# Second linear attention of a perceiver stack: the four works of a step in the order output, products, grams, projection

## The chip, the cores and the metric

One core of a Trainium2 chip runs the whole program in one launch. The metric is the device time of one execution in microseconds, lower is better. Engines are named as in the profile: PE (TensorE, with PEld for its weight loads), DVE (VectorE), ACT (ScalarE), POOL (GpSimd), SP (SyncE).

## The reference, cut to what matters

Two layers, each a cross attention, a self attention and a feed-forward part. The change touches the self attention of the second layer, which has no softmax: a row of scores is divided by its length. It works on 32 sequences of 64 tokens with 16 heads of 8.

```python
def _L1_attn_ref(x, w_qkv, w_out, b_out, norm_g, norm_b):       # x: 32 x 64 x 128
    qkv = jnp.einsum('bnm,om->bno', x, w_qkv).reshape(b, n, 3, h, d)
    q, k, v = [jnp.transpose(qkv[:, :, i], (0, 2, 1, 3)) for i in range(3)]
    dots = jnp.einsum('bhid,bhjd->bhij', q, k)
    norm = jnp.sqrt(jnp.sum(dots * dots, axis=-1, keepdims=True))
    attn = dots / jnp.maximum(norm, EPS) * norm_g + norm_b
    out = jnp.einsum('bhij,bhjd->bhid', attn, v)
    out = jnp.transpose(out, (0, 2, 1, 3)).reshape(b, n, dim)
    return jnp.einsum('bnm,om->bno', out, w_out) + b_out

x = x + _L1_attn_ref(_layernorm(x, axis=-1), ...)
x = x + _L1_ffn_ref(_layernorm(x, axis=-1), ...)                # the next stage
```

## The kernel before

`program` (L2504) runs five parts one after the other, each in a block of its own: all engines end a block before any of them begins the next. The part in question is `linear_attention_1` (L783), the first half of the last part; `moe_top1` (L1021) follows it.

The 2048 tokens are held as 16 tiles of 128 tokens, in NG = 4 groups of GT = 4 tiles. Without a softmax the scores need not be formed: the kernel makes the grams k'k and k'v of each sequence, masks them to the own head, and multiplies q by both. A group goes through four works:

- **project(g)**: PE turns the normed tokens (`turn`, L858) into a bank of the scalar lane, ACT copies them to `xnT` (L938), PE waits for that copy (L865) and multiplies each of the four tiles by `wqkv` (L869) into the vector lane; DVE copies each result to `qkv` (L955).
- **grams(g)**: PE waits until DVE has copied the four `qkv` tiles of the group (L873), turns q (L858), which ACT copies to `qT` (L939), and fills four banks with grams (L881); DVE masks each (L961) into `gram`.
- **products(g)**: PE waits for the masks and for `qT` (L888, L889) and fills four banks (L894 with q, L898 with ones); DVE copies each to `y` (L967). Then DVE runs a chain in which each instruction waits for the one before: L969, L970, L972; ACT takes the root (L930, `products` of ACT at L928, which waits for DVE at L929); L974, L975, L976, L978, L982, L984, which frees `att` of the group.
- **output(g)**: PE waits for `att` (L904), turns it (L858), ACT copies to `attT` (L933), PE waits for that copy (L906) and makes the residual and the output projection in one bank (L911, L913); ACT copies it to `x_tok` (L936).

A lane (L498) has two banks: PE may fill a bank only when the copy two fills back has emptied it. PE, DVE and ACT each run their instructions in the order in which `skewed` (L827) lists the works, so a wait of one of them holds up all that the engine has behind it. With seven values of `g`, `skewed` gives, per engine, P for project, G for grams, R for products, O for output, with the group's number: P0 / P1 G0 / P2 G1 R0 / P3 G2 R1 O0 / G3 R2 O1 / R3 O2 / O3. DVE has nothing in an output; ACT has the root alone in products. Before the loop DVE norms all groups (`Norm.vector`, L119). SP loads the constants ahead of it and POOL adds the bias row to the residual (L848); neither takes part in the loop.

Of the kernel before, what the change touches and what calls it, by code (L numbers as in the profile page):

```python
# [782 lines left out]
def linear_attention_1(nc, io, x_tok, ident, moe_sems):  # L783
# [5 lines left out]
    with ExitStack() as stack:  # L789
# [37 lines left out]
        def skewed(project, grams, products, output):  # L827

            for g in range(NG + 3):
                for step, work in enumerate((project, grams, products, output)):  # L830
                    if 0 <= g - step < NG:
                        work(g - step)

# [17 lines left out]
        def _(pe):  # L851
# [51 lines left out]
            def output(g):  # L903
# [12 lines left out]
                s(fill)  # L916

            skewed(project, grams, products, output)

        @block.scalar  # L920
        def _(act):
            take = Take(act, sl)
            for _ in range(sl.banks):
                act.activation(scratch[:, 0:1], ident[:, 0:1], ACT.Copy).then_inc(sl.free, 1)
                act.wait_ge(sl.free, _ + 1)
            nm.scalar(act)

            def products(g):  # L928
                act.wait_ge(square_ready, g + 1)  # L929
                act.activation(length[:, :], square[:, :], ACT.Sqrt).then_inc(length_ready, 1)  # L930

            def output(g):
                take(lambda bank: act.activation(attT[:, :], bank, ACT.Copy))  # L933
                if g == 0:
                    act.wait_ge(xb_ready, 1)
                take(lambda bank: act.activation(x_tok[:, tiles(g), :], bank.rearrange("p (c d) -> p c d", c=GT), ACT.Copy))  # L936

            skewed(lambda g: take(lambda bank: act.activation(xnT[:, tokens(g)], bank, ACT.Copy)),  # L938
                   lambda g: take(lambda bank: act.activation(qT[:, g % 2, :], bank, ACT.Copy)), products, output)  # L939

        @block.vector
        def _(dve):
# [22 lines left out]
            def products(g):  # L965
# [19 lines left out]
                dve.wait_ge(att_ready, g + 1)  # L985

            skewed(project, grams, products, lambda g: None)


# [1610 lines left out]
```

## Time and profile before

| | us |
|---|---|
| median of 3 runs | 1765.41 |
| lowest, highest | 1754.26, 1769.01 |
| the profiled execution | 1764.97 |
| its span, first to last instruction | 1763.1 |
| first and last instruction of the part in question | 1560.97 to 1646.68 |

The profile is of one execution. The span leaves out what lies around the first and the last instruction, here 1.87 us. Times in a timeline count from the span's start. The granted clock (PEclk) of a window is 1.00 when TensorE ran at 2.4 GHz all through it and 0.50 at 1.2 GHz.

### The profile page before, as it was taken

To read this page: it belongs to the slowest core of one execution; us is meant where nothing else is said; L and a number is where in the kernel's file an instruction comes from. 1 tells how busy PE (TensorE), PEld (TensorE's weight loads), DVE (VectorE), ACT (ScalarE), POOL (GpSimd) and SP (SyncE) were. 2 spreads that over 40 slices of the span, in tenths; PEclk is the share of its full clock that TensorE was granted. 3 is DMA by queue.
4 is the path that set the end of the run, shared out by engine and by line. 5 is a ranking of instruction groups with operands and counts; after the bars stand their busy time and mean duration, and the time that the engine had idled before them with its cause. 6 is when DMAs were issued, how large, how long until landed. Compare 5 with 4: busy or idle time off the path is not lost. (4 is left out here: it accounts for less than half of the span.)

```text
span 1763.1 us, 55813 instructions
## 1 busy us (share of the span) xinstructions
PE 1496.4 (85%) x23195; PEld 1046.8 (59%) x23195; DVE 1185.6 (67%) x3860; ACT 780.4 (44%) x1079; POOL 519.8 (29%) x344
## 2 busy tenths in 40 slices
PE   5887786988776679999999999999999999967537
PEld 3555454655544257676767676666667676744437
DVE  4555564666645668878888787888887878566513
ACT  2333212235432245565656565656555556611214
POOL 0001000004320344444535353535353444110044
PEclk9999886998768889999999999999999999989669
DMA  8897002000001421212222221213131212000275
GB/s 293 301 351 281 14 1 67 0 1 1 1 1 38 167 95 63 96 67 93 76 83 90 69 95 64 101 59 103 56 105 59 101 63 73 3 10 1 75 270 181
DMA packets 62821, 161.66 MB, mean 92 GB/s; under 512 B 12914, under 2 KB 33045, under 8 KB 62240
## 3 DMA queue, kind: packets, MB, share of 16 engines
q1 hardware_dynamic: 61088, 155.23, 25.0%
q8 instruction: 170, 2.79, 0.7%
q0 software_dynamic: 1504, 3.17, 0.5%
q14 instruction: 59, 0.48, 0.1%
HBM read 112.80 MB, written 6.66 MB: 68 GB/s over the span
## 5 line engine op out<-in xcount | busy, mean ns | idle before, releaser
L2366 ACT ACTIVATE xa_prob<-xa_ps_e,xa_key_fill 128x1024 f32<-128x1024 f32 (+1 forms) x416 | 458.4, 1113 | 366.8 <-PE xa_ps_e L2243 364.8
L2403 DVE CUSTOM_DVE_ANT_0 xa_junk<-xa_ps_s,xa_fill_row 128x512 f32<-128x512 f32 x768 | 490.4, 688 | 71.9 <-PE xa_ps_s L2205 34.4
L2243 PEld LDWEIGHTS xa_ps_e<-xa_qb,xa_keys 64*128 64x128 bf16 x9984 | 289.5, 95 | 115.1 <-issue 51.7
L2243 PE MATMUL xa_ps_e<-xa_qb,xa_keys 64*128 64x128 bf16 x9984 | 349.4, 217 | 8.9 <-DVE xa_qb L2427 8.3
L2256 PE MATMUL xa_ps_o<-xa_prob,xa_vals 128*32 128x192 f32 (+1 forms) x3328 | 203.9, 333 | 0.5 <-ACT xa_prob L2366 0.4
L2205 PE MATMUL xa_ps_s<-xa_keys,xa_qb_top 64*128 64x512 bf16 x768 | 147.9, 382 | 22.5 <-DVE xa_tops L2403 11.5
L2120 POOL TENSOR_TENSOR xa_k_rest<-xa_kf,xa_k_part 128x1601 f32<-128x1601 f32 x32 | 103.6, 3237 | 181.5 <-ACT xa_k_part L2342 181.5
L2184 PE MATMUL xa_ps_s<-xa_ctxT,xa_wkT 128*128 128x512 f32 (+1 forms) x256 | 123.7, 572 | 22.0 <-DMA xa_ctxT<-in_ctxT 21.6
L2150 POOL TENSOR_SCALAR xa_fill_row<-xa_mask_row 128x1601 f32<-128x1601 uint8 x32 | 48.9, 1529 | 309.2 <-DVE xa_top_parts L2420 298.8
L2389 DVE SCALAR_TENSOR_TENSOR xa_kf<-xa_ps_s,xa_bk,xa_mask_row 128x512 f32<-128x512 f32 (+1 forms) x128 | 80.7, 632 | 69.4 <-PE xa_ps_s L2184 69.2
L2190 PE MATMUL xa_ps_s<-xa_wvT,xa_ctxT 128*128 128x128 f32 (+1 forms) x832 | 124.6, 289 | 0.0
L2259 PEld LDWEIGHTS xa_ps_o<-xa_prob,xa_vals 128*32 128x32 f32 (+1 forms) x3328 | 108.3, 110 | 26.8
L2259 PE MATMUL xa_ps_o<-xa_prob,xa_vals 128*32 128x64 f32 (+1 forms) x3328 | 122.7, 219 | 0.0
L2190 PEld LDWEIGHTS xa_ps_s<-xa_wvT,xa_ctxT 128*128 128x128 f32 (+1 forms) x832 | 99.0, 187 | 22.3 <-DVE xa_vals L2438 8.4
L2125 POOL TENSOR_TENSOR xa_k_part<-xa_k_rest,xa_k_part 128x1601 bf16<-128x1601 f32 x32 | 104.0, 3251 | 22.9 <-issue 14.7
L2256 PEld LDWEIGHTS xa_ps_o<-xa_prob,xa_vals 128*32 128x32 f32 (+1 forms) x3328 | 70.9, 109 | 47.5 <-issue 31.7
L443 ACT ACTIVATE xa_prob<-xa_ps_s,xa_shift 128x512 f32<-128x512 f32 x64 | 37.2, 593 | 96.3 <-DVE xa_shift L474 96.3
L2437 DVE COPY xa_vals<-xa_ps_s 128x384 f32<-128x384 f32 (+1 forms) x128 | 61.3, 479 | 24.0 <-PE xa_ps_s L2190 21.9
L2184 PEld LDWEIGHTS xa_ps_s<-xa_ctxT,xa_wkT 128*128 128x128 f32 x256 | 40.6, 195 | 45.3 <-issue 20.2
L325 PE MATMUL xa_ps_s<-xa_ctxT,xa_fold 128*64 128x512 f32 (+1 forms) x256 | 51.6, 548 | 18.4 <-DMA xa_ctxT<-in_ctxT_by_chunk 13.9
L2205 PEld LDWEIGHTS xa_ps_s<-xa_keys,xa_qb_top 64*128 64x128 bf16 x768 | 37.3, 94 | 50.2 <-DVE xa_tops L2403 44.2
L2403 DVE DVE_READ_ACCUMULATOR2_ANT xa_tops<- 128x1 f32 x768 | 63.7, 83 | 0.0
(355 smaller groups left out, 2267.9 us busy)
## 6 DMA issues: line engine op xcount, KB each, us to landing
xa_keys<-xa_k_part SPq DMA_DIRECT2D x384, 100.1 KB, 2.5
xa_ctxT<-in_ctxT_by_chunk SPq DMA_DIRECT2D x16, 1601.0 KB, 9.7
xa_ctxT<-in_ctxT SPq DMA_DIRECT2D x32, 800.5 KB, 4.9
xa_ctx<-in_ctx SPq DMA_DIRECT2D x32, 768.0 KB
moe_weights<-in_L_ffn_w SPq DMA_DIRECT2D x23, 578.0 KB, 5.7
xa_mask_row<-in_mask_row SPq DMA_DIRECT2D x32, 200.1 KB, 5.2
xa_vals<-in_vals_row SPq DMA_DIRECT2D x2, 1664.0 KB, 12.8
moe_sorted_x<-moe_empty_row SPq DMA_DIRECT2D x1, 2967.0 KB
```

The source lines that it names most:

```text
L2120: pool.tensor_tensor(k_rest[:, :], kf[:, :], k_part[0][:, :], ALU.subtract).then_inc(rest_ready, 1)
L2125: pool.tensor_tensor(k_part[2][:, :], k_rest[:, :], k_part[1][:, :], ALU.subtract).then_inc(part_ready[2], 1)
L2184: pe.matmul(out[:, 0:w], wk[:, :], ctxT[x % 2][:, c:c + w], start=True, stop=True).then_inc(s_full, 1)
L2190: last = pe.matmul(out[0:r, (j % 4) * D:(j % 4 + 1) * D], ctxT[x % 2][:, j * P:j * P + r], wv[:, :], start=True, stop=True)
L2205: pe.matmul(ps_s[:, (k + t) % BANKS, 0:w], flat(qb_top[x % 2][rows, a, :, :]), keys[x % 3][rows, a, c:c + w], start=True, stop=True).then_ ...
L2243: last = pe.matmul(ps_e[0:r, k % 2, t, a * P:(a + 1) * P], keys[b % 3][rows, a, j * P:j * P + r], flat(qb[b % 2][i][rows, a, :, :]), start ...
L2256: pe.matmul(ps_o[32 * k:32 * k + 32, 0:3 * S], vals[b % 2][0:r, j, k, :], p[0:r, 3 * S * k:3 * S * (k + 1)], start=(j == 0), stop=(j == NC ...
L2259: last = pe.matmul(ps_o[32 * k:32 * k + 32, 3 * S:4 * S], vals[b % 2][0:r, j, 4 + k, :], p[0:r, (A_HEADS + k) * S:(A_HEADS + k + 1) * S], ...
L2366: act.activation(prob[u % 3][0:r, :], flat(ps_e[0:r, k % 2, :, :]), ACT.Exp, bias=key_fill[0:r, b, j:j + 1], scale=SCALE).then_inc(e_free, 1)
L2389: dve.scalar_tensor_tensor(out=kf[:, c:c + w], in0=src[:, 0:w], scalar=bk[:, 0:1], in1=mask_row[x % 2][:, c:c + w], op0=ALU.add, op1=ALU.m ...
L2403: dve.tensor_tensor_reduce(spare[:, 0:w], src[:, 0:w], fill_row[:, c:c + w], 1.0, -3.0e38, ALU.add, ALU.max, tops[:, PAIRS * t + a, piece: ...
L2437: dve.tensor_copy(dst[:, :, 0:4, 0:3 * HD], src[:, :, 0:cut].rearrange("p j (k d) -> p j k d", k=4))
```

## The change

The works of a step are run from the last of the list to the first, on every engine. The set of works in a step stays the same: P0 / G0 P1 / R0 G1 P2 / O0 R1 G2 P3 / O1 R2 G3 / O2 R3 / O3. No instruction is added or removed, and no buffer changes.

```diff
@@ linear_attention_1 @@
         def skewed(project, grams, products, output):
 
             for g in range(NG + 3):
-                for step, work in enumerate((project, grams, products, output)):
+                for step, work in reversed([*enumerate((project, grams, products, output))]):
                     if 0 <= g - step < NG:
                         work(g - step)
```

## Rows read from the trace of the kernel before

**Rows 1.** The page's head.

```profile
span 1763.1 us, 55813 instructions
```

**Rows 2.** Groups by line, window 1560:1647: busy, mean ns | idle before, releasers.

```profile
L869 PE MATMUL la_vector_lane<-la_wqkv,la_xnT 128*128 128x384 f32 x32 | 14.0, 571 | 9.3 <-ACT la_xnT L938 7.5 <-DVE la_qkv L955 1.8
...
L911 PE MATMUL la_scalar_lane<-la_xb,all_ident 128*128 128x512 f32 x8 | 6.4, 894 | 8.3 <-ACT la_attT L933 8.3
```

**Rows 3.** Timeline of PE: start, us, line, out<-in, xcount [idle before <-releaser].

```profile
1583.68 0.66 PE L858 MATMUL la_scalar_lane<-all_ident,la_xn 128*128 128x128 f32 x4
1585.02 3.12 PE L869 MATMUL la_vector_lane<-la_wqkv,la_xnT 128*128 128x384 f32 x8 [0.69 <-ACT la_xnT L938]
1587.98 0.60 PE L858 MATMUL la_scalar_lane<-all_ident,la_qkv 128*128 128x128 f32 x4
1588.51 3.90 PE L881 MATMUL la_vector_lane<-la_qkv 64*128 64x256 f32 x16
1592.42 0.65 PE L894 MATMUL la_vector_lane<-la_gram,la_qT 128*64 128x256 f32 x4
...
1596.22 0.66 PE L858 MATMUL la_scalar_lane<-all_ident,la_xn 128*128 128x128 f32 x4
1599.39 1.56 PE L869 MATMUL la_vector_lane<-la_wqkv,la_xnT 128*128 128x384 f32 x4 [2.52 <-ACT la_xnT L938]
...
1615.57 2.08 PE L911 MATMUL la_scalar_lane<-la_xb,all_ident 128*128 128x512 f32 x2 [2.52 <-ACT la_attT L933]
...
1618.88 0.60 PE L858 MATMUL la_scalar_lane<-all_ident,la_qkv 128*128 128x128 f32 x4
...
1623.39 0.65 PE L894 MATMUL la_vector_lane<-la_gram,la_qT 128*64 128x256 f32 x4
...
1630.36 1.13 PE L911 MATMUL la_scalar_lane<-la_xb,all_ident 128*128 128x512 f32 x2 [2.52 <-ACT la_attT L933]
...
1632.31 0.65 PE L894 MATMUL la_vector_lane<-la_gram,la_qT 128*64 128x256 f32 x4
...
1644.02 1.13 PE L911 MATMUL la_scalar_lane<-la_xb,all_ident 128*128 128x512 f32 x2 [0.74 <-ACT la_attT L933]
```

**Rows 4.** Timeline of DVE, same columns.

```profile
1574.63 1.20 DVE L955 COPY la_qkv<-la_vector_lane 128x384 f32<-128x384 f32 x2 [0.48 <-PE la_vector_lane L869]
...
1587.53 1.20 DVE L955 COPY la_qkv<-la_vector_lane 128x384 f32<-128x384 f32 x2 [0.36 <-PE la_vector_lane L869]
...
1596.34 0.56 DVE L967 COPY la_y<-la_vector_lane 128x384 f32<-128x384 f32 x1 [0.39 <-PE la_vector_lane L898]
1596.93 0.69 DVE L969 TENSOR_TENSOR la_prod<-la_qkv,la_y 128x512 f32<-128x512 f32 x1
...
1601.42 0.69 DVE L984 TENSOR_TENSOR la_att<-la_att,la_prod 128x512 f32<-128x512 f32 x1
...
1620.65 1.49 DVE L961 TENSOR_TENSOR la_gram<-la_vector_lane,la_own 128x512 f32<-128x512 f32 x2 [2.36 <-PE la_vector_lane L881]
```

**Rows 5.** Timeline of ACT and of SP's queue, same columns.

```profile
1598.60 0.26 ACT L930 ACTIVATE la_length<-la_square 128x64 f32<-128x64 f32 x1 [9.39 <-DVE la_square L972]
1598.76 0.58 ACT L938 ACTIVATE la_xnT<-la_scalar_lane 128x512 f32<-128x512 f32 x1
...
1646.08 0.60 ACT L936 ACTIVATE all_x_tok<-la_scalar_lane 128x512 f32<-128x512 f32 x1 [2.11 <-PE la_scalar_lane L913]
1646.94 0.33 SPq L1087 DMA_DIRECT2D moe_gate<-in_L_ffn_gate_wT  x1
```

**Rows 6.** Windows: length, busy of PE, PEld, DVE, ACT, POOL (x instructions), PEclk, DMA, GB/s.

```profile
1599.00:1603.00 4.00, 1.80 (x5) 0.92 (x6) 3.79 (x8) 0.34 (x1) 0.00 (x0) 1.00 0.00 0
...
1615.00:1617.00 2.00, 1.43 (x2) 0.84 (x3) 1.80 (x5) 0.52 (x2) 0.00 (x0) 0.54 0.00 0
...
1630.00:1634.00 4.00, 3.64 (x24) 2.10 (x26) 3.46 (x7) 0.91 (x2) 0.00 (x0) 1.00 0.00 0
...
1638.00:1642.00 4.00, 2.72 (x6) 1.69 (x7) 3.47 (x8) 0.74 (x2) 0.00 (x0) 0.63 0.01 4
```

## The prediction, made before the changed kernel was run

> **What bounds the stage now.** I read the page's head first: the part in question is 86 us of a span of 1763.1 us [rows 1], so only some per cent are at stake. Then the groups by line in that part, to see what PE waits for; then the timelines of PE, DVE and ACT side by side, because in each of them a wait holds up what stands behind it; last the clock of PE by windows. Letters are those of the section on the kernel: P, G, R, O for project, grams, products, output, with the group's number.
>
> In the loop PE is the engine that mostly works, and its own waits are for ACT before L869 (7.5 us) and before L911 (8.3 us), and for DVE before L869 (1.8 us) [rows 2]. The PE timeline shows two kinds of the ACT wait. The plain one is 0.69 us: the turned bank has to be copied before PE goes on. The long one is 2.52 us [rows 3]. Its cause stands in the ACT timeline: the copy at 1598.76 came right behind the root L930 at 1598.60, and that had waited for DVE's squares [rows 5]. After every R, ACT holds the root ahead of the next copy, and the root waits for DVE's chain. That chain is the second thing to see: from the end of the last y copy (1596.34 + 0.56 = 1596.90) to the end of L984 (1601.42 + 0.69 = 1602.11) DVE spends 5.21 us [rows 4], and nothing can be taken from the vector lane during it.
>
> So what matters is what PE has at hand behind each R. Before it is P3 behind R0, and an O behind R1, R2 and R3. An O takes nothing from DVE: it uses the scalar lane alone. The chain of R3 too runs beside O2.
>
> **The price of each work, unhindered, from start to the start of the next on PE** [rows 3]:
>
> - P: 1583.68 to 1585.02 is 1.34, to 1587.98 another 2.96, sum 4.30 us.
> - G: 1587.98 to 1592.42, 4.44 us, of which 0.53 is the turning (to 1588.51).
> - R: 1592.42 to 1596.22, 3.80 us.
> - O: turning and copy as in P, 1.34; the output projection at the full clock 1630.36 to 1632.31, 1.95; sum 3.29 us. Behind the last L911 the copy to x_tok ends after 1646.68 - 1644.02 = 2.66 us [rows 3, 5].
>
> **What the change moves.** Nothing is added or removed, no DMA is issued in another place, and POOL and SP have no part in the loop. Behind R0, R1, R2 there is now a G, and O2 comes ahead of R3, which leaves nothing between R3 and O3.
>
> What goes: behind each root the next ACT copy is qT, for which PE does not wait until the next R. So the long ACT wait shrinks to the plain one at P3, O0, O1 and O2: 4 x (2.52 - 0.69) = 7.3 us. The 1.8 us wait of P3 for DVE goes, since P now follows G and not R. The masks of a group are done long before its R.
>
> What comes: G behind R needs DVE. PE can turn q and fill two banks; the third must wait until DVE has masked the first, and that stands behind the chain. In the trace of before, G3 met DVE with both banks full: the first mask began at 1620.65 [rows 4] and PE had finished G3 at 1623.39 [rows 3], 2.74 us on. I take that for each of the three.
>
> **The new timetable**, 0.04 us put in for a handover between engines. P0 is as before; DVE ends its copies at 1574.63 + 1.20 = 1575.83 [rows 4].
>
> 1. G0 must now wait for that copy: 1575.87, + 4.44 = 1580.31.
> 2. P1 to 1584.61. R0 needs a bank that P1's third copy frees: that copy ends 2.51 + 0.60 behind L869 (1587.53 - 1585.02, then half of 1.20) [rows 3, 4], at 1584.76, so R0 starts at 1584.80 and ends at 1588.60.
> 3. The last y copy ends 0.68 behind R's end (1596.90 - 1596.22), the chain 5.21 later: 1594.49. G1 turns at 1588.60 and has its two banks full at 1591.08 (0.53 + half of 3.90). First mask 1594.53, G1 done 1597.27. Unhindered it would be 1593.04: 4.23 us lost.
> 4. P2 to 1601.57, O0 to 1604.86, R1 to 1608.66; chain to 1614.55; G2 done 1617.33. The cycle is 20.06 us.
> 5. P3, O1, R2 the same, and G3 done one cycle on: 1637.39. O2 to 1640.68, R3 to 1644.48.
> 6. Chain of R3 to 1650.37, and nothing beside it: 5.9 us in which PE has no work. O3 turns at 1650.41, L911 at 1651.75, x_tok ready at 1654.41.
>
> Before that was 1646.68 [rows 5]. So the order alone costs 7.7 us: the 7.3 and 1.8 are given back and more, by 3 x 4.23 for the grams and 5.9 at the end. The next part cannot take any of it: SP issues its first DMA at 1646.94 [rows 5], behind the end of the block, so all of the next part moves.
>
> **The clock.** PE stands still for 2.52 us four times before. Behind two of these gaps the granted clock stays 1.00 (1599 to 1603, 1630 to 1634), behind two it is 0.54 and 0.63 [rows 6], the 1.2 GHz level for part of it. What it costs is in the timeline: the output projection of O0 took 1618.88 - 1615.57 = 3.31 us at the lower level, that of O1 1.95 [rows 3], so 1.36 us. The new timetable has three gaps of 4.1 us (1591.08 to 1595.26, as the mask takes 0.69) and one of 5.9 us. No row has this exact case. Bounds: nothing, if the clock holds as behind half of the 2.52 us gaps; and 5.7 us a gap, if all up to the end of the next P (1.95 of G, 0.60 of turning, 3.12 of L869) took twice as long. I take 1.4 for each of the four, since the 1.36 was read behind a gap of the same kind and these gaps are longer: 5.6 us. The two losses of before are already in the 1646.68.
>
> The Trainium skill, "TensorE: Matmul & The Clock Gate", Part 1, says that the clock gate falls back to half rate on idling and that the point at which it does so drifts from run to run. By it all four longer gaps would pay, which is the same 5.6; by the share of two in four that the rows show it would be 2.8 and the sum 2.8 lower.
>
> **Sum**: 7.7 + 5.6 = 13.3 us on the profiled execution's 1764.97 gives 1778.3 us. That execution lies 0.44 below the median of the runs shown, so I give 1778.3 for the median too.
>
> **Rivals.**
>
> - *The clock holds* behind the new gaps: 1764.97 + 7.7 = 1772.7 us. For it: two of four gaps in the rows. Against it: the new gaps are 1.6 times as long or more. Chance 0.18.
> - *The clock stays low longer*, into P, about 3 us for each of the three grams gaps and 2 at the end: 7.7 + 11 gives 1783.7; at the upper bound, 7.7 + 3 x 5.7 + 2, 1791.8 us. For it: PE has a further pause of 0.69 us in each P behind the gap. Against it: O0 and O2 had their clock back within their 3.3 us. Chance 0.20.
> - *No change*: gap for gap, one wait takes the place of another, 1765 us. For it: PE loses about 12 us to waits before, most of it to the same chain. Against it: the trade comes out even only if the end were free, and R3's chain has nothing beside it by construction. Chance 0.08.
> - *Faster*: the exposed chain is the one mechanism. If DVE were done by the time G's two banks are full, three gaps of 4.23 and most of the 5.9 vanish and the gains stand: 1764.97 - 7.3 - 1.8 - 1.4 (a clock loss less) = 1754.5 us. It decides where the chain is 3.3 us shorter than 5.21, since 13.3 is four times that. All its instructions and their order are the same, so against it speaks everything in the rows. Chance 0.04.
>
> My forecast has 0.50.
>
> **How the numbers follow.** The range reaches from just above no change to the lower part of the upper bound, 1767 to 1788. A measurement of this kernel tells about 1% from no change, so 17.7 us. Slower by over 1% needs more than 1783.1: most of the second rival and a tail of the forecast, 0.22. Faster by over 1% needs less than 1747.8, beyond the one rival: 0.02. Within 1%: 0.76.
>
> **What would show it.** The part should end about 13 us later from its start. Before L881 PE should wait three times about 4.1 us for DVE's masks (L961), at the third bank. The waits before L869 and L911 should all be near 0.7 us at the full clock. Before O3's turning there should be about 5.9 us of idle PE, ended by L984. The clock should be at its lower level behind each of the four. The other parts should stay as they are. It would be wrong if G's third bank did not wait for the chain, if the last gap was filled, or if the clock, rather than the order, made most of the difference.

## The result, and the profile after

| | before | after |
|---|---|---|
| median | 1763.78 us (6 runs) | 1787.1 us (6 runs, 1784.24 to 1792.83) |
| the profiled execution, its span | 1764.97, 1763.1 | 1787.22, 1785.4 |
| the part: first L104 to end of last L936 | 1561.39 to 1646.68, 85.29 | 1561.19 to 1668.38, 107.19 |

The ratio is 1.0145, interval 1.0116 to 1.0173: the change makes the kernel slower. The part grew by 21.9 us of the span's 22.3. By the ratio the time stands at 1.0145 x 1765.41 = 1791.0 us beside the median known at the prediction, which had 1778.3 and a range up to 1788.

Page of the kernel after, its head (span and instructions):

```profile
span 1785.4 us, 55813 instructions
```

Groups by line of the kernel after in the window 1560:1669, with the columns of [rows 2]:

```profile
L881 PE MATMUL la_vector_lane<-la_qkv 64*128 64x256 f32 x64 | 21.2, 487 | 12.3 <-DVE la_gram L961 12.3
L869 PE MATMUL la_vector_lane<-la_wqkv,la_xnT 128*128 128x384 f32 x32 | 17.5, 709 | 5.7 <-ACT la_xnT L938 5.7
...
L911 PE MATMUL la_scalar_lane<-la_xb,all_ident 128*128 128x512 f32 x8 | 6.4, 893 | 2.7 <-ACT la_attT L933 2.7
...
L858 PE MATMUL la_scalar_lane<-all_ident,la_att 128*128 128x128 f32 x16 | 3.4, 353 | 5.9 <-DVE la_att L984 5.9
```

The waits for ACT that [rows 2] show before L911 have shrunk from 8.3 to 2.7 us, the one of L869 for DVE is gone. L881 now waits 12.3 us for the masks and O3's turning 5.9 us for the chain. And L869, the same 32 matmuls, takes 709 ns where it took 571.

Timeline of PE after, from G1 on:

```profile
1588.52 0.66 PE L858 MATMUL la_scalar_lane<-all_ident,la_qkv 128*128 128x128 f32 x4
1589.11 1.99 PE L881 MATMUL la_vector_lane<-la_qkv 64*128 64x256 f32 x8
1595.19 3.78 PE L881 MATMUL la_vector_lane<-la_qkv 64*128 64x256 f32 x8 [4.10 <-DVE la_gram L961]
1598.90 1.11 PE L858 MATMUL la_scalar_lane<-all_ident,la_xn 128*128 128x128 f32 x4
1600.70 4.89 PE L869 MATMUL la_vector_lane<-la_wqkv,la_xnT 128*128 128x384 f32 x8 [0.69 <-ACT la_xnT L938]
1605.42 0.60 PE L858 MATMUL la_scalar_lane<-all_ident,la_att 128*128 128x128 f32 x4
1606.71 1.13 PE L911 MATMUL la_scalar_lane<-la_xb,all_ident 128*128 128x512 f32 x2 [0.69 <-ACT la_attT L933]
...
1619.13 3.78 PE L881 MATMUL la_vector_lane<-la_qkv 64*128 64x256 f32 x8 [4.10 <-DVE la_gram L961]
...
1629.34 0.60 PE L858 MATMUL la_scalar_lane<-all_ident,la_att 128*128 128x128 f32 x4
...
1643.03 3.78 PE L881 MATMUL la_vector_lane<-la_qkv 64*128 64x256 f32 x8 [4.09 <-DVE la_gram L961]
...
1652.25 0.82 PE L894 MATMUL la_vector_lane<-la_gram,la_qT 128*64 128x256 f32 x4
...
1662.16 1.11 PE L858 MATMUL la_scalar_lane<-all_ident,la_att 128*128 128x128 f32 x4 [5.88 <-DVE la_att L984]
```

G's first two banks take 1.99 us, its last two, the same work, 3.78. P2's L869 takes 4.89 us where [rows 3] have 3.12. The windows say why (columns as in [rows 6]):

```profile
1589.00:1594.50 5.50, 2.10 (x10) 1.42 (x8) 4.87 (x11) 0.74 (x2) 0.00 (x0) 1.00 0.00 0
1594.75:1595.00 0.25, 0.00 (x0) 0.00 (x0) 0.25 (x1) 0.00 (x0) 0.00 (x0) 0.50 0.00 0
1595.00:1604.50 9.50, 8.62 (x18) 5.23 (x19) 3.23 (x6) 0.60 (x1) 0.00 (x0) 0.50 0.00 0
1605.00:1618.00 13.00, 9.34 (x60) 5.25 (x58) 7.57 (x15) 1.93 (x4) 0.00 (x0) 1.00 0.00 1
1619.00:1628.50 9.50, 8.69 (x18) 5.29 (x19) 3.17 (x6) 0.60 (x1) 0.00 (x0) 0.50 0.00 0
1643.00:1652.50 9.50, 8.78 (x24) 5.91 (x26) 1.96 (x3) 0.74 (x2) 0.00 (x0) 0.50 0.00 1
1662.00:1669.00 7.00, 4.89 (x14) 3.17 (x14) 0.29 (x4) 1.50 (x4) 0.31 (x1) 0.50 0.01 2
```

Behind every grams gap TensorE ran at 1.2 GHz (0.50) for the whole 9.5 us looked at. G1's gap ended at 1595.19. Up to 1594.50 the clock was still granted in full, from 1594.75 on it was at the lower level, so it fell about half a microsecond before PE went on.

### The profile page after: what moved, and what is told of

Same layout as the page of the kernel before. It is cut to its first block and busy times, and to the rows that moved or that the text cites. A ratio compares the mean times of both kernels' runs of the same rounds, so it can differ in the third digit from the quotient of the medians.

```text
span 1785.4 us, 55813 instructions
## 1 busy us (share of the span) xinstructions
PE 1509.0 (85%) x23195; PEld 1052.4 (59%) x23195; DVE 1184.9 (66%) x3860; ACT 780.6 (44%) x1079; POOL 520.0 (29%) x344
## 5 line engine op out<-in xcount | busy, mean ns | idle before, releaser
L2190 PEld LDWEIGHTS xa_ps_s<-xa_wvT,xa_ctxT 128*128 128x128 f32 (+1 forms) x832 | 99.0, 187 | 22.3 <-DVE xa_vals L2438 8.4
L2437 DVE COPY xa_vals<-xa_ps_s 128x384 f32<-128x384 f32 (+1 forms) x128 | 61.4, 479 | 24.0 <-PE xa_ps_s L2190 21.9
```

Of the source, the lines that this page charges most:

```text
L2190: last = pe.matmul(out[0:r, (j % 4) * D:(j % 4 + 1) * D], ctxT[x % 2][:, j * P:j * P + r], wv[:, :], start=True, stop=True)
L2437: dve.tensor_copy(dst[:, :, 0:4, 0:3 * HD], src[:, :, 0:cut].rearrange("p j (k d) -> p j k d", k=4))
```

## The experiments

Lengths of the part run from the first L104 to the end of the last copy to `x_tok`. That is the number to compare between single executions: what runs ahead of the part shifted its start between 1551 and 1569 us from one execution to another. A helper added to a kernel moves its line numbers; `la_idle` is the bank that nobody reads. Each unread matmul is two entries in a trace, so 14 of them stand there as x28. A kernel without a ratio ran once.

| kernel | part, us | ratio to before, interval |
|---|---|---|
| before | 85.29 | |
| after | 107.19 | 1.0145, 1.0116 to 1.0173 |
| after, gaps filled | 92.80 | 1.0045, 1.0019 to 1.0071 |
| before, waits filled | 83.24 | 0.9991, 0.9962 to 1.002 |
| after, R3 ahead of O2 | 105.32 | |
| the same, gaps filled | 90.40 | |
| after, P's pause filled | 106.01 | |
| after, gaps half filled | 99.17 | |
| order R, O, G, P, copy ahead of the root | 97.14 | |
| after, four vector banks | 89.56 | 1.0033, 1.0005 to 1.0062 |
| before, copy ahead of the root | 91.09 | 1.003, 1.0007 to 1.0054 |
| the same, gaps filled | 81.94 | 0.9995, 0.9974 to 1.0015 |
| before, copy ahead, four banks | 77.65 | 0.9951, 0.9924 to 0.9978 |
| the same, end filled | 76.28 | 0.9946, 0.992 to 0.9971 |

### Order or clock

```diff
+            def keep_busy(n):
+                for _ in range(n):
+                    pe.matmul(idle[:, 0:P], ident[:, :], ident[:, :], start=True, stop=True)
...
+                        if g > 0 and (u, half) == (1, 0):
+                            keep_busy(14)
...
             def output(g):
+                if g == NG - 1:
+                    keep_busy(20)
                 pe.wait_ge(att_ready, g + 1)
```

> The changed kernel with matmuls nobody reads (ident by ident, into a spare PSUM bank): 14 ahead of the third bank of G1, G2 and G3, 20 ahead of the wait of O3. They lie inside the waits of the changed kernel (4.1 and 5.9 us), so order and waits stay. Theory (clock): the order costs the 7.7 us of the timetable and all the rest of the 21.9 us that the part grew is TensorE at 1.2 GHz behind the gaps. Then the clock stays 1.00 through the loop and the part, from its first L104 to the end of its last L936, falls from 107.2 us to about 93, the whole to about 1.005 of before. Rival (order): the waits cost more than the timetable says; the part stays near 107 us and the ratio near 1.0145.

Timeline of PE of this kernel (L889 is the old L881, L863 the old L858, L874 the old L869; L858 is now the unread matmul), then its clock over the rest of the loop:

```profile
1579.03 1.99 PE L889 MATMUL la_vector_lane<-la_qkv 64*128 64x256 f32 x8
1580.95 3.39 PE L858 MATMUL la_idle<-all_ident 128*128 128x128 f32 x28
1585.12 1.99 PE L889 MATMUL la_vector_lane<-la_qkv 64*128 64x256 f32 x8 [0.78 <-DVE la_gram L971]
1587.04 0.66 PE L863 MATMUL la_scalar_lane<-all_ident,la_xn 128*128 128x128 f32 x4
1588.38 3.12 PE L874 MATMUL la_vector_lane<-la_wqkv,la_xnT 128*128 128x384 f32 x8 [0.69 <-ACT la_xnT L948]
1591.34 0.60 PE L863 MATMUL la_scalar_lane<-all_ident,la_att 128*128 128x128 f32 x4
...
1639.91 0.66 PE L863 MATMUL la_scalar_lane<-all_ident,la_att 128*128 128x128 f32 x4 [1.22 <-DVE la_att L994]
```

```profile
1566.00:1644.00 78.00, 68.81 (x423) 45.35 (x421) 44.88 (x80) 9.65 (x19) 0.69 (x1) 1.00 0.00 1
```

The third bank still starts 6.1 us behind the first (1585.12 - 1579.03; 1595.19 - 1589.11 in the kernel after): the wait for DVE is untouched, PE only does useless work in it. With that the clock stays up and the part is 14.4 us shorter, 107.19 to 92.80. So of the 21.9 us the order makes 7.5 and the clock 14.4, when the kernel before is taken with its own two clock losses.

For the kernel before, 8 such matmuls behind the turning in P3, O0, O1 and O2:

> The kernel before with 8 such matmuls (about 2.1 us) in each of the four 2.52 us waits for ACT, in P3, O0, O1 and O2. Clock theory: the two losses of 1.36 us or a little more go, the part falls from 85.3 us to about 82.5. Rival: the matmuls cost as much as they bring, or the waits end later for them: 85.3 us or more.

The part went to 83.24, 2.05 us less; the ratio shows no difference that can be told. It is 0.7 us above the 82.5 expected, as O3 now stands still for 0.75 us until DVE has ended the chain of R3. At the full clock on both sides the order costs 92.80 - 83.24 = 9.6 us, which leaves 12.3 of the 21.9 to the clock.

### The end term

```diff
-                for step, work in reversed([*enumerate((project, grams, products, output))]):
+                order = reversed([*enumerate((project, grams, products, output))]) if g < NG + 1 else enumerate((project, grams, products, output))
+                for step, work in order:
```

> The changed kernel, but step 5 runs R3 ahead of O2, as before the change. Order theory of the end term: O2 (3.3 us, 5.5 at the lower clock) goes under R3's chain, PE's idle time ahead of O3 falls from 5.9 us to under 2.7, and the part becomes 3 to 5 us shorter, 102 to 104 us. If the end term was only clock, the part stays at 107.

Only 1.9 us. Timeline of PE of this kernel, first fill of R3 (L895) and O2's turning (L859):

```profile
1647.44 1.12 PE L895 MATMUL la_vector_lane<-la_gram,la_qT 128*64 128x256 f32 x4 [0.83 <-issue]
...
1653.41 0.66 PE L859 MATMUL la_scalar_lane<-all_ident,la_att 128*128 128x128 f32 x4
...
1660.16 1.06 PE L859 MATMUL la_scalar_lane<-all_ident,la_att 128*128 128x128 f32 x4
```

O3 no longer waits with nothing beside it, but R3 now stands behind G3's gap and runs at 1.2 GHz for three of its four banks: 5.97 us where [rows 3] have 3.80. So I took the clock out of it as well:

> The changed kernel with R3 ahead of O2 and with unread matmuls in the gaps of G1 to G3 (14) and in O2's wait for ACT (8): the end term alone, at the full clock. Order theory: 92.8 us less O2's 3.3 us, so 89.5. Rival: the 1.9 us that R3 ahead of O2 brought without the filling was all that the end term is worth: 91.

90.40, 2.4 us under the 92.80. The missing 0.9 of O2's 3.3 is a wait which O2 had hidden: R3 directly behind G3 stands still for 0.83 us in the row above.

### Why each gap costs 4 us and not 1.4

Two kernels from the one after: 3 unread matmuls in P's pause between turning and L869 (the long gaps stay); and the gaps filled with 8 in place of 14.

```diff
                 turn(lambda c: nm.xn[:, GT * g + c, :])
+                if g >= 2:
+                    keep_busy(3)
```

> The changed kernel with 3 such matmuls in the 0.69 us pause of P2 and P3, while PE waits for ACT's copy; the long gaps stay. Theory: that pause is what keeps the clock low for 9.9 us behind a gap; with it filled the clock comes back earlier, by 3 us or more, and the part is 1.5 us or more shorter for each of P2 and P3. Rival: the low stretch is set at the gap and the pause has no part in it: 9.9 us as before, part 107 us or a little over.

Windows of 16 us around the gaps of G1, G2 and G3, first of the kernel after, then of this one:

```profile
1592.00:1608.00 16.00, 11.44 (x29) 6.88 (x30) 7.20 (x12) 1.19 (x2) 0.00 (x0) 0.68 0.00 0
1616.00:1632.00 16.00, 11.50 (x30) 6.94 (x31) 7.15 (x12) 1.19 (x2) 0.00 (x0) 0.68 0.00 1
1640.00:1656.00 16.00, 12.28 (x52) 7.29 (x54) 6.50 (x11) 1.19 (x2) 0.00 (x0) 0.68 0.00 1
```

```profile
1588.00:1604.00 16.00, 11.60 (x42) 7.96 (x44) 7.70 (x13) 1.36 (x3) 0.00 (x0) 0.79 0.00 0
1611.00:1627.00 16.00, 11.97 (x40) 8.12 (x40) 7.33 (x13) 1.19 (x2) 0.00 (x0) 0.68 0.00 0
1634.50:1650.50 16.00, 12.21 (x44) 7.10 (x46) 6.00 (x10) 1.19 (x2) 0.00 (x0) 0.57 0.00 1
```

Each us at the lower level takes 0.5 off the sum, so a mean of 0.68 over 16 us means 10.2 us there, 0.79 means 6.7 and 0.57 means 13.8. In the kernel after it was 10.2 us behind each gap. With the pause filled it was 6.7 us behind G1, and from the third bank to O0's turning it took 8.94 us (1591.71 to 1600.65) for 10.23. But behind G2, where the pause was filled as well, it was 10.2 us as before, and behind G3, where nothing had changed, 13.8. Over the three gaps the sum is the same in both kernels, and the part gained only 1.2 us. One execution of this kind does not show that the pause keeps the clock low; a run further down speaks against it.

> The changed kernel with 8 unread matmuls in place of 14 in the gaps of G1 to G3, so that some 2.2 us of idle time is left in each, and none ahead of O3. Theory: what costs is the idle time of 4.1 us as a whole; with 2.2 us the clock mostly holds, and the part is 94 to 97 us (93 plus O3's 2.2 and perhaps one loss). Rival: any gap ahead of the third bank costs the same 9.9 us of low clock: 105 us or more.

The part is 99.17, between the two expectations, and the three gaps, alike to 0.01 us, did not all do the same. The third banks in the timeline:

```profile
1598.43 1.99 PE L889 MATMUL la_vector_lane<-la_qkv 64*128 64x256 f32 x8 [2.12 <-DVE la_gram L969]
...
1618.34 3.78 PE L889 MATMUL la_vector_lane<-la_qkv 64*128 64x256 f32 x8 [2.11 <-DVE la_gram L969]
...
1642.55 1.99 PE L889 MATMUL la_vector_lane<-la_qkv 64*128 64x256 f32 x8 [2.11 <-DVE la_gram L969]
```

A gap of 2.1 us lost the clock once in three, as those of 2.52 us did twice in four [rows 6]; the gaps of 4.1 us lost it three times in three in the kernel after, and each time in the other kernels that leave them unfilled. A loss, once there, was as dear as behind 4.1 us: 10.5 us from the third bank to the next turning (1618.34 to 1628.85).

### Fewer waits, more time

Order R, O, G, P on PE and DVE, and on ACT the root between the two copies of an output:

```diff
-                for step, work in reversed([*enumerate((project, grams, products, output))]):
+                for step, work in ((2, products), (3, output), (1, grams), (0, project)):
...
                 take(lambda bank: act.activation(attT[:, :], bank, ACT.Copy))
+                if g + 1 < NG:
+                    root(g + 1)
```

> The changed kernel's pairing of grams behind the last works, but with the output moved behind products: R, O, G, P in a step, and ACT takes the root between the two copies of an output. Order theory: O (3.3 us) and the turning and two banks of G (2.5 us) cover the 5.9 us from R's end to the chain's end, so the gaps of G2 and G3 shrink from 4.1 us to under 0.5 and O2 covers part of R3's; only G1 keeps its 4.1 us and its clock loss of about 4. Part about 88 us (83.7 by the timetable at full clock). Rival: whatever runs behind R, the part stays above 100.

The gaps of G2 and G3 fell to 0.95 us, the wait before O3 to 2.59, as the timetable has it; the part is 97.14 and not 88, because P3 and R3 ran at the lower clock all the same (L869 of P3 took 5.49 us). G3's last two banks, straight behind a gap of only 0.95 us, took 3.77 us in place of 1.99. The kernel before with the same move in ACT's list shows it better:

```diff
+            def project(g):
+                take(lambda bank: act.activation(xnT[:, tokens(g)], bank, ACT.Copy))
+                if g == NG - 1:
+                    root(0)
             def output(g):
                 take(lambda bank: act.activation(attT[:, :], bank, ACT.Copy))
+                if g + 1 < NG:
+                    root(g + 1)
```

> The kernel before, with one thing of ACT's list moved: the copy of the next work (xnT of P3, attT of O0, O1, O2) stands ahead of the root instead of behind it. PE and DVE keep the order of before. It takes the 1.84 us by which each of those four waits is long. Timetable: P3 gains nothing, as it then waits for the chain; G3 meets the chain by 0.9 us, so O0 with G3 gains 2.3; O1 gains 1.8; O2 0.7, since O3 waits for the chain of R3. The part falls from 85.3 to about 80.5 us and, if the clock losses go with the waits, to 79; ratio about 0.997. Rival: the root comes later for the copy ahead of it and the chain is longer by as much: 85 us.

Timeline of PE, P3 and G2, and a window from the end of the gap on:

```profile
1602.29 1.56 PE L869 MATMUL la_vector_lane<-la_wqkv,la_xnT 128*128 128x384 f32 x4 [0.69 <-ACT la_xnT L933]
1607.49 2.93 PE L869 MATMUL la_vector_lane<-la_wqkv,la_xnT 128*128 128x384 f32 x4 [3.64 <-DVE la_qkv L961]
1610.21 1.06 PE L858 MATMUL la_scalar_lane<-all_ident,la_qkv 128*128 128x128 f32 x4
1611.20 6.63 PE L881 MATMUL la_vector_lane<-la_qkv 64*128 64x256 f32 x16
```

```profile
1607.50:1623.50 16.00, 16.00 (x52) 8.72 (x52) 5.95 (x10) 0.60 (x1) 0.00 (x0) 0.50 0.01 1
```

Every ACT wait is down to 0.69 us, and the kernel is slower than before, 1.003: in P3 the two waits of 2.52 and 1.8 us [rows 2, 3] had become 0.69 and one of 3.64. Behind the larger one the clock stayed at its lower level for 16 us, through all of G2 and nearly all of R1, although PE was busy in every one of them and no pause stood between. So a long stretch at 1.2 GHz needs no pause like P's. I had not expected that: from P3 to O3 the waits in the timeline add up to 11.9 us, where those of before make 12.6, and the time rose. With matmuls in P3's wait and in the 2.59 us ahead of O3 it comes back:

> The same, with unread matmuls in what idle time is left: 10 inside P3 ahead of its third bank, 8 ahead of the wait of O3. If any clock is lost in the kernel above, it comes back here: part 79 to 80.5 us, ratio 0.996 to 0.997. If nothing was lost there, the two are the same.

81.94 us against 91.09. It was 1.4 us above the timetable's upper figure, as R3 waits 1.28 us for a copy of y that the timetable did not have, and the whole can't be told from before.

### Taking the cause of the gap away

```diff
-        vl = Lane(m, "vector_lane")
+        vl = Lane(m, "vector_lane", 4)
```

> The changed kernel with four banks in the vector lane in place of two, nothing else. Theory: the gap of 4.1 us ahead of G's third bank is there because two banks are all that PE can fill while DVE is in the chain. With four, PE fills all of G (3.9 us) and turns P's tokens, and waits at P's first bank for about 0.9 us; so the losses of G1 to G3 fall from 4.2 to about 0.9 us each and with them the clock losses; O3's 5.9 us stays, with its 2.2. Part about 85 us (83 at full clock), ratio near 1.000. Rival: PE waits for something else of R or G (qT behind the root), the part stays above 100.

```profile
1586.50 2.96 PE L881 MATMUL la_vector_lane<-la_qkv 64*128 64x256 f32 x16
1589.39 0.66 PE L858 MATMUL la_scalar_lane<-all_ident,la_xn 128*128 128x128 f32 x4
1592.68 4.51 PE L869 MATMUL la_vector_lane<-la_wqkv,la_xnT 128*128 128x384 f32 x8 [2.62 <-DVE la_gram L961]
```

No wait before G's third bank: it was the depth of the lane. All of G now takes 2.96 us and not 3.90 (the last section has the reason), so PE reaches P sooner and waits 2.62 us there, of which 0.9 was expected beside the plain 0.69. That still loses the clock. 89.56 us, against 85 expected and 107.19.

The order of before, ACT's copy ahead of the root, and four banks; and the same with 8 unread matmuls ahead of O3's wait:

> The order of before, with ACT's copy ahead of the root and four banks in the vector lane. Timetable: P3 behind R0 fills all four banks without DVE, G2 waits 1.7 us for the first of them to be emptied, O3 2.6 us for the chain. Part 77.6 us at full clock, 78 to 80 with a loss at O3, ratio 0.995 to 0.997. Rival: the clock is lost somewhere as behind P3 with two banks (13 us at 1.2 GHz there): 83 us or more.

> The same with 8 unread matmuls ahead of the wait of O3: part 77.6 to 78.5 us, ratio 0.995 to 0.996, the clock 1.00 from the second group's projection to the end of the part. If it is no better than the kernel without them, O3's gap of 2.6 us costs no clock.

77.65 and 76.28 us. These beat both kernels, 0.9951 and 0.9946 of before; between the two of them the runs decide nothing. From R0 to O0 PE has one wait left that is not plain, G2's. Its row and two windows, of the first of the two kernels:

```profile
1604.10 4.59 PE L881 MATMUL la_vector_lane<-la_qkv 64*128 64x256 f32 x16 [1.92 <-DVE la_qkv L961]
```

```profile
1604.20:1605.20 1.00, 1.00 (x6) 0.88 (x8) 1.00 (x3) 0.00 (x0) 0.00 (x0) 1.00 0.00 0
1605.50:1612.00 6.50, 6.50 (x29) 3.31 (x26) 3.06 (x5) 0.00 (x0) 0.00 (x0) 0.50 0.00 0
```

So these kernels lose the clock too: it fell a good microsecond after a gap of 1.92 us had ended, and G2's 16 matmuls took 4.59 us in place of 2.96. The second kernel does the same behind 1.91 us, so its clock was not at 1.00 to the end of the part, as had been expected. That 77.65 us is the timetable's figure for the full clock is luck: the timetable was too long by what the clock then cost. G2's gap was not filled in any run.

## Why the prediction was wrong

**The order's term held.** G behind R meets the chain at its third bank: 4.10, 4.10 and 4.09 us of idle PE, 4.1 foretold. O3 waits 5.88 us with nothing beside it, 5.9 foretold. The plain waits are 0.69, the one of P3 for DVE is gone. G1's third bank started at 1595.19 in a part that began 0.2 us sooner, where the timetable had 1595.26. Filled, so at the full clock, the part is 7.5 us longer than the profiled execution of before; the term said 7.7. (The list in the prediction, 3 x 4.23 and 5.9 less 7.3 and 1.8, makes 9.5. The timetable's 7.7 is lower for the most part because its end was set against a kernel before that has two clock losses in it. With both kernels filled 9.6 was measured.) Of the end term R3 ahead of O2 gives back 2.4 us, not the 3.3 of O2, as G3's last mask is then in the way.

**The term that failed is the clock**: "I take 1.4 for each of the four", 5.6 us. It measured 14.4. By gap, kernel after against the one with its gaps filled: from the third bank to the next turning 10.23 against 6.22 us (1585.12 to 1591.34), so 4.0; the same behind G2 (1619.13 to 1629.34, 10.21) and, up to R3, behind G3 (9.22 against 5.21); at O3 6.22 against 4.00 us, 2.2; R3 0.2. Three times 4.0, 2.2 and 0.2 make the 14.4.

What was wrong in its working: 1.36 us was read off an output that had its clock back within 3.3 us, and taken as the price of a fall of the clock. It is the price of one short stretch at the lower level. In the kernel before, a window around O0's gap has:

```profile
1614.00:1620.00 6.00, 4.43 (x17) 3.18 (x18) 3.76 (x8) 1.60 (x4) 0.00 (x0) 0.72 0.00 0
```

That is 3.4 us at 1.2 GHz. Behind G's gaps it was 10.2. O0's 1.36 us are 0.4 for each of its 3.4. At that rate, an estimate, 10.2 us cost 4.1, and 4.0 was measured: the rate was right and the length was not. The prediction took the length over from one place to another, though its reason (a longer gap) spoke only for whether the clock would fall.

The second rival came nearest, with 3 us a gap, 1783.7 us in sum and 1791.8 at its bound. Its reason, P's pause, is not shown: filling the pause left the sum of the three stretches as it was, and with ACT's copy ahead of the root the clock stayed low for 16 us of unbroken work. What sets the length stays open. What PE has to do there differs as well (grams in the long stretches of the loop, the residual and the output projection in the short ones of before), and no run separates this. Nor is it settled when the clock falls: three gaps of 2.1 us alike in all that the timelines show had two outcomes. The Trainium skill, "TensorE: Matmul & The Clock Gate", Part 1, says that the point of change moves from run to run, as the gate's look at the engine does not start with the kernel; the uneven outcomes of equal gaps agree with it. That all four of the longer gaps would pay was right.

The sum with the measured term is 7.5 + 14.4 = 21.9 us, the growth of the part. The prediction named it as a sign of being wrong that the clock, rather than the order, makes most of the difference, and so it came. Slower by over 1% had been given 0.22: the forecast's range was drawn around the short loss, although the bound from the rows reached 1791.8.

## What to carry to other kernels

Where several works of a software pipeline share an in-order engine, put behind the work with the long chain on another engine one that needs nothing of it, and leave one such work for the last chain; reversing the list undoes both. A stall of TensorE costs its own length and what runs at half clock behind it. Here the second was 14.4 us beside the order's 7.5, and it turned a kernel with slightly shorter waits into a slower one. Do not carry the price of one such fall to another place: the stretch at 1.2 GHz was 3.4 us in one place, 10.2 in another and over 16 in a third. To separate the two, fill the gap with matmuls that nobody reads and measure the stage, not the whole; and before moving work, see whether the gap is only the depth of a lane.

## What the runs showed that I had not expected

- With four banks in place of two the same 16 grams matmuls took 2.96 us in place of 3.90, with no wait shown in either. The first two banks take the grams of the first 64 tokens of each tile, from partitions 0 to 63, the last two those of the other 64. With four banks matmuls of the second bank and of the third run side by side: in the 0.76 us that begin 0.97 us into G, the trace has 9 matmuls where before has 5. With two banks the third fill must wait until the first is emptied. The overlap makes most of the 0.94 us. The starts in the trace put the rest, and the 0.27 us by which P's 8 matmuls became shorter (2.85 for 3.12), at the third fill, the first that takes a bank over. Windows of PE alone (busy, instructions, PEclk, DMA, GB/s), of before and of the kernel after with four banks:

```profile
1589.48:1590.24 0.76, 0.76 (x5) 1.00 0.00 0
1587.47:1588.23 0.76, 0.76 (x9) 1.00 0.00 0
```

- TensorE worked without a break from 1595.19 to 1600.01 us in the kernel after (3.78 us of grams, then 1.11 of turning) and its clock stayed at 1.2 GHz throughout, and on to some 1604.8. With ACT's copy ahead of the root it worked without a break from 1607.50 to 1623.50, all of it at 1.2 GHz.
- Waits that are slightly shorter in total can cost more: with ACT's copy ahead of the root the part went from 85.29 to 91.09 us, and from there to 81.94 by useless work alone.
